# Fields in three families (9, 9, 8) instead of two (14, 12), and a row buffer for each tile

## The edit

The fields are split in three families: a (0 to 8), c (9 to 17) and b (18 to 25). The first block of rows of `pairs` holds all products within one family and a row of ones (45 + 45 + 36 + 1 = 127 rows); it is multiplied with all 27 thirds. The second block holds the 18 single fields of a and c and the 81 products of one a with one c field (99 rows); it is multiplied with the thirds 18 to 26 alone, which is 36 columns of `diag` for a slot instead of 108. The second block goes first. The 81 mixed products are one DVE instruction. Matmuls with folded weights are 26 + 8 for a tile instead of 44, and those of the first layer (`w1p`, `w1x`) are 2 + 2 instead of 2 + 4. The gathered rows have a buffer for each tile instead of two in turn, and GpSimd waits for nothing between gathers. Fields arrive in parts of 9, 9, 5 and 3 instead of 14, 9 and 3. The folding of the weights is rewritten to match.

```diff
-SPLIT = 14
-BASE = 5
...
-PARTS = [(0, SPLIT), (SPLIT, LATE), (LATE, FIELDS)]
+N_A, N_C, N_B = 9, 9, 8
+C0, B0 = N_A, N_A + N_C
...
+AA_AT, CC_AT = 0, triangle(N_A)
+BB_AT = CC_AT + triangle(N_C)
+ONE_ONE = BB_AT + triangle(N_B)
+ROWS1 = ONE_ONE + 1
+SINGLES = N_A + N_C
+ROWS2 = SINGLES + N_A * N_C
+ROWS = ROWS1 + ROWS2
+THIRDS2 = THIRD - B0
+PER_BANK2, PER_BANK1 = 8, 4
+RUNS2, RUNS1 = SLOTS // PER_BANK2, SLOTS // PER_BANK1
+RUNS = RUNS2 + RUNS1
...
+PARTS = [(0, C0), (C0, B0), (B0, 23), (23, FIELDS)]
...
-        emb = sb("emb", [P, 2, FIELDS * EMB])
+        emb = sb("emb", [P, TILES, FIELDS * EMB])
...
             for t in range(TILES):
-                if t >= 2:
-
-                    pool.wait_ge(emb_ready, len(PARTS) * (t - 1))
-                for f in range(FIELDS):
-                    if t:
-
-                        pool.wait_ge(emb_in[f], 16 * t)
...
+                for part, (first, stop) in enumerate(PARTS):
+                    for f in range(first, stop):
...
+            def multiply_mixed():
+
+                shape = [P, N_A, N_C, SLOTS]
+                mixed = pairs[:, :, ROWS1 + SINGLES:ROWS].rearrange("p s (a c) -> p a c s", c=N_C)
+                a_rows = in_psum(0, 0, C0).rearrange("p (a s) -> p a s", s=SLOTS).unsqueeze(2).broadcast_to(shape)
+                c_rows = emb_t[:, C0:B0, :].unsqueeze(1).broadcast_to(shape)
+                return nc.vector.tensor_tensor(mixed, c_rows, a_rows, ALU.mult)
...
+            def multiply_late(n):
+
+                place_fields(n, 2)
+                place_diag(2)
+                multiply_same(2, range(*PARTS[2]))
+                place_fields(n, 3)
+                place_diag(3).then_inc(diag_ready, 1)
+                multiply_same(3, range(*PARTS[3])).then_inc(pairs_ready, 1)
...
             for n in range(1, TILES):
-                multiply_low(n)
+
+                dve.wait_ge(pairs_ready, n)
+                if n == 1:
+
+                    dve.wait_ge(diag_shared, 2)
+                place_fields(n, 0)
+                place_fields(n, 1)
+
+                dve.wait_ge(tri_ready, RUNS * (n - 1) + RUNS2)
+                copy_singles(0)
+                copy_singles(1)
+                multiply_mixed().then_inc(mixed_ready, 1)
+
+                dve.wait_ge(tri_ready, RUNS * n)
+                multiply_same(0, range(*PARTS[0]))
+                multiply_same(1, range(*PARTS[1]))
+                place_diag(0)
+                place_diag(1)
                 add_dense(n - 1)
-                multiply_high(n)
-
+                multiply_late(n)
...
+            def make_triples(n):
+
+                pe.wait_ge(mixed_ready, n + 1)
+                pe.wait_ge(diag_ready, n + 1)
...
+                for run in range(RUNS):
+                    if run == RUNS2:
+                        pe.wait_ge(pairs_ready, n + 1)
+                    if run < RUNS2:
+                        per_bank, first_slot, rows, first_row, thirds = PER_BANK2, run * PER_BANK2, ROWS2, ROWS1, B0
+                    else:
+                        per_bank, first_slot, rows, first_row, thirds = PER_BANK1, (run - RUNS2) * PER_BANK1, ROWS1, 0, 0
+                    width = GROUPS * (THIRD - thirds)
...
                         last = nc.tensor.matmul(
-                            tri_ps[0:ROWS[t], run % BANKS, q * width:(q + 1) * width],
-                            pairs[:, s, START[t]:START[t + 1]],
-                            diag[:, s, :, :].rearrange("p g l -> p (g l)"), start=True, stop=True)
+                            tri_ps[0:rows, run % BANKS, q * width:(q + 1) * width],
+                            pairs[:, s, first_row:first_row + rows],
+                            diag[:, s, :, thirds:THIRD], start=True, stop=True)
                     last.then_inc(tri_ready, 1)
 
             def make_z(n):
...
+                pe.wait_ge(tri_used, n * RUNS + RUNS2)
+                for l in range(N_B):
+                    nc.tensor.matmul(z_ps, fold2_t[0:ROWS2, l, :], triples2[0:ROWS2, l, :], start=(l == 0), stop=False)
+                nc.tensor.matmul(z1_ps, w1p[0:ROWS2, 1, :], triples2[0:ROWS2, N_B, :], start=True, stop=False)
+
+                pe.wait_ge(tri_used, n * RUNS + RUNS)
+                nc.tensor.matmul(z1_ps, w1p[0:ROWS1, 0, :], triples1[0:ROWS1, ONE, :], start=False, stop=False)
+                for l in range(FIELDS):
+                    if l == B0:
+
+                        pe.wait_ge(stack_made, n + 1)
+                        for m in range(STACKS):
+                            last = nc.tensor.matmul(z1_ps, w1x[:, m, :], stacked[:, m, :],
+                                                    start=False, stop=(m == STACKS - 1))
+                        last.then_inc(z_ready, 1)
+                    last = nc.tensor.matmul(z_ps, fold1_t[0:ROWS1, l, :], triples1[0:ROWS1, l, :],
+                                            start=False, stop=(l == FIELDS - 1))
                 last.then_inc(z_ready, 1)
```

More of the change, by code:

```diff
@@ L68, with groups @@
 VECS = B2_AT + 1
-W2_PIECES = [(SPLIT, FIELDS), (BASE, SPLIT), (0, BASE)]
-EARLY, MOST = 4, 12
+W2_PIECES = [(0, 8), (8, 16), (16, FIELDS)]
 APART = 128
[L78 to L90, removed]
-PARTS = [(0, SPLIT), (SPLIT, LATE), (LATE, FIELDS)]
-def pairs_with(j):
[L96 to L100, removed]
+def groups(first, stop, size):
+    return [(a, min(a + size, stop)) for a in range(first, stop, size)]
+SAME_FOLDS = groups(0, FIELDS, 4)
+CROSS_FOLDS = [groups(0, C0, 2), groups(C0, B0, 2), groups(B0, FIELDS, 2)]
+FOLDS = len(SAME_FOLDS) + sum(len(g) for g in CROSS_FOLDS)
+A_FOLDED = len(SAME_FOLDS) + len(CROSS_FOLDS[0])
+C_FOLDED = A_FOLDED + len(CROSS_FOLDS[1])
+B_THIRDS, AC_THIRDS, MIXED = groups(B0, FIELDS, 4), groups(0, B0, 4), groups(0, N_B, 4)
+PARTS = [(0, C0), (C0, B0), (B0, 23), (23, FIELDS)]
+PLACE = {0: (0, 0), 1: (1, 0), 2: (0, N_A), 3: (1, N_C)}
+def pairs_with(j):
+    first, at = (0, AA_AT) if j < C0 else (C0, CC_AT) if j < B0 else (B0, BB_AT)
+    return at + triangle(j - first), first
 def build(nc, ids, tables, vecs, dense, w1, w2, wt1, wt2, out):
@@ L129, in build @@
         ident = sb("ident", [P, P])
[L130 to L133, removed]
+        w1s = sb("w1s", [H, ROWS1])
+        v_a = sb("v_a", [H, CROSS_A])
+        v_c = sb("v_c", [H, CROSS_C])
+        v_b = sb("v_b", [H, CROSS_B])
         w1q = sb("w1q", [H, STACKS, 4, QUAD])
@@ L175, in build @@
         vecs_in = sem("vecs_in")
-        emb_in = [sem(f"emb_in{f}") for f in range(FIELDS)]
+        emb_in = [[sem(f"emb_in{t}_{part}") for part in range(len(PARTS))] for t in range(TILES)]
         ident_made = sem("ident_made")
+        blank = sem("blank")
         cleared = sem("cleared")
@@ L220, in build, with in_psum, spread_diag @@
         WARM_UP = 16
[L221 to L247, removed]
+        W1_BANK = FOLDS % BANKS
+        def in_psum(part, first, stop):
+            bank, base = PLACE[part]
+            at = base - PARTS[part][0]
+            return emb_ps[:, bank, (first + at) * SLOTS:(stop + at) * SLOTS]
+        def spread_diag(copy, first, stop, placed):
+            for g in range(GROUPS):
                 rows = slice(EMB * g, EMB * (g + 1))
@@ L316, in _, with both_ways @@
             last.then_inc(w1s_made, 1)
-            dve.wait_ge(w1c_made, 1)
-            dve.wait_ge(cleared, 1)
[L319 to L326, removed]
+            def both_ways(dst, rows, cols):
+                return nc.vector.tensor_tensor(dst, w1_sb[:, rows, cols],
+                                               w1_sb[:, cols, rows].rearrange("h j i -> h i j"), ALU.add)
@@ L381, in place_fields @@
-            def place_fields(n, part, and_diag=True):
-                first, stop = PARTS[part]
-                for f in range(first, stop):
-                    dve.wait_ge(emb_in[f], 16 * (n + 1))
-                nc.vector.transpose(in_psum(first, stop), emb[:, n % 2, first * EMB:stop * EMB]).then_inc(emb_placed, 1)
+                    n_i = j + 1 - i
+                    other = in_psum(part, j, j + 1).unsqueeze(1).broadcast_to([P, n_i, SLOTS])
+                    last = nc.vector.tensor_tensor(rows_of(at, n_i), emb_t[:, i:j + 1, :], other, ALU.mult)
@@ L463, in _ @@
-            for turn in range(2):
-                if turn:
-                    dve.wait_ge(added, 1)
-                for l in range(MIDDLE):
-                    for c in range(MIDDLE):
-                        if (l > c) == turn:
-                            row = pairs_with(SPLIT + max(l, c))[0] - START[HIGH] + min(l, c)
-                            dst = fold_t[HIGH][:, MID_STOP:FIELDS, row]
-                            let_pool_read()
-                            last = nc.vector.tensor_tensor(dst, dst, middle[:, l, c, :], ALU.add)
-                last.then_inc(added, 1)
@@ L487, in _ @@
-            last.then_inc(added, 1)
-            dve.wait_ge(added, 4)
-            for i in range(1, SPLIT):
-                a, j = slice(0, min(i, BASE)), slice(max(i, BASE), SPLIT)
```

(164 more changed lines are left out.)

364 lines of the change are left out of this document (111 added, 253 removed).

## The computation

```python
def _cin_layer(x_prev, x0, W, b):
    return jnp.einsum('bik,bjk,hij->bhk', x_prev, x0, W) + b[None, :, None]

e = jnp.stack([tbl_0[ids[:, 0]], ..., tbl_25[ids[:, 25]]], axis=1)   # 512 x 26 x 32
x1 = _cin_layer(e, e, W1, b1)
x2 = _cin_layer(x1, e, W2, b2)
z = jnp.sum(jnp.concatenate([x1, x2], axis=1), axis=-1)               # 512 x 256
h = jnp.concatenate([z, dense_ctx], axis=1)
h = jnp.maximum(h @ W_top1 + b_top1, 0.0)
h = jnp.maximum(h @ W_top2 + b_top2, 0.0)
y = h @ W_top3
```

## The kernel as it stood

| what | us |
|---|---|
| median of 3 runs (174.02 to 174.21) | 174.2 |
| the profiled execution's own time | 174.63 |
| its span | 172.8 |
| PE busy (88%) | 151.6 |
| DVE busy (65%) | 112.3 |
| ACT busy (56%) | 97.3 |
| POOL busy (58%) | 99.9 |
| the gathers' share of the chain that ended last (POOL) | 33% |
| `triples` matmuls on PE, 512 instructions | 51.6 |
| matmuls with `fold` on PE, 352 instructions | 40.0 |
| products of the same half on DVE, 104 instructions | 46.4 |
| mean granted TensorE clock, as a share of full speed | 0.961 |

### Profiler output for the unedited kernel

The page is one execution under the profiler, slowest core; times in us unless marked ns, Lnnn a source line. Parts: engine busy times, 40 slices in busy tenths (PEclk is TensorE's granted clock), DMA queues, the critical chain, the costliest instruction groups (busy, mean ns, idle before and its releaser), DMA issues.

```text
span 172.8 us, 3612 instructions
## 1 busy us (share of the span) xinstructions
PE 151.6 (88%) x1274; PEld 144.9 (84%) x1274; DVE 112.3 (65%) x473; ACT 97.3 (56%) x218; POOL 99.9 (58%) x111
## 2 busy tenths in 40 slices
PE   6899999446998999669999986899999669999984
PEld 6889996346997999659999984899999569999983
DVE  1684699999998994499379519962990899000010
ACT  2069988694795930228996012699901149991021
POOL 5777777777777777777777777777776000000000
PEclk9999999555899999999999999999999999999999
DMA  5980100010000100001000101000100000000000
GB/s 122 363 287 13 21 11 15 14 13 17 11 15 15 19 12 15 12 13 17 11 15 11 15 11 15 13 15 12 14 12 13 2 0 0 0 6 0 4 0 0
DMA packets 5343, 5.09 MB, mean 29 GB/s; under 512 B 2353, under 2 KB 4529, under 8 KB 5330
## 3 DMA queue, kind: packets, MB, share of 16 engines
q0 software_dynamic: 3360, 1.72, 6.7%
q1 hardware_dynamic: 1906, 3.15, 5.4%
q10 hardware_dynamic: 64, 0.07, 0.2%
HBM read 4.93 MB, written 0.00 MB: 29 GB/s over the span
## 4 chain that ended last, share of the span: by engine, by line
PE 42%; POOL 33%; issue 13%; DVE 6%; DMA 3%; ACT 1%; DVEq 0%; POOLq 0%
POOL emb L287 33%; PE tri_ps L640 17%; PE zh_ps L652 17%; PE h_ps L682 3%; DVE diag L249 3%; DMA emb<-in_tbl,idx 2%; PE zy_ps L662 2%; DMA idx<-in_ids 1%; DVE pairs L362 1%; ACT triples L796 1%; PE tri_ps L682 1%; PE zy_ps L657 1%; DVE emb_ps L386 1%; PE zh_ps L700 1%; DVE pairs L378 1%
## 5 line engine op out<-in xcount | busy, mean ns | idle before, releaser
L287 POOL DMA_INDIRECT emb<-in_tbl,idx x104 | 98.5, 947 | 32.3 <-issue 31.4
L796 ACT COPY triples<-tri_ps 112x352 f32<-112x352 f32 (+1 forms) x64 | 50.1, 862 | 8.9 <-PE tri_ps L640 8.8
L640 PE MATMUL tri_ps<-diag,pairs 128*112 128x108 f32 (+1 forms) x512 | 51.6, 263 | 2.9 <-DVE diag L249 2.5
L640 PEld LDWEIGHTS tri_ps<-diag,pairs 128*112 128x112 f32 (+1 forms) x512 | 50.6, 178 | 4.3 <-issue 3.3
L362 DVE TENSOR_TENSOR pairs<-emb_t,emb_ps 128x32 f32<-128x32 f32 (+6 forms) x104 | 46.4, 595 | 0.4
L652 PE MATMUL zh_ps<-triples,fold 106*128 106x128 f32 (+1 forms) x352 | 40.0, 275 | 0.0
L652 PEld LDWEIGHTS zh_ps<-triples,fold 106*128 106x128 f32 (+1 forms) x352 | 39.6, 192 | 0.0
L249 DVE COPY diag<-emb_ps 32x288 f32<-32x288 f32 (+2 forms) x42 | 18.2, 432 | 1.2
L812 ACT ACTIVATE z_sb<-zh_ps,b2x 128x128 f32<-128x128 f32 x4 | 1.5, 368 | 26.1 <-PE zh_ps L652 26.1
L533 DVE TENSOR_SCALAR h_sb<-tri_ps,vec_sb 128x128 f32<-128x128 f32 x2 | 0.6, 345 | 20.6 <-PE tri_ps L682 20.6
L577 PE MATMUL tri_ps<-w1s,w_sb 128*128 128x184 f32 x52 | 12.6, 324 | 0.0
(11 more groups left out here) (99 smaller groups left out, 158.5 us busy)
## 6 DMA issues: line engine op xcount, KB each, us to landing
emb<-in_tbl,idx POOLq DMA_INDIRECT x104, 2.4
wt_sb<-in_W_top SPq DMA_DIRECT2D x2, 512.0 KB, 8.5
w_sb<-in_L_rec_W SPq DMA_DIRECT2D x1, 768.0 KB, 6.0
w_sb<-in_L_rec_W SPq DMA_DIRECT2D x1, 576.0 KB, 7.1
w_sb<-in_L_rec_W SPq DMA_DIRECT2D x1, 338.0 KB, 4.6
w_sb<-in_L_rec_W SPq DMA_DIRECT2D x1, 320.0 KB, 7.5
idx<-in_ids SPq DMA_DIRECT2D x1, 52.0 KB, 2.3
dense_sb<-in_dense_ctx ACTq DMA_DIRECT2D x1, 32.0 KB, 2.1
```

The lines of the kernel that those rows point to most:

```text
L287: nc.gpsimd.indirect_dma_start(out=emb[:, t % 2, col:col + EMB], out_offset=None, in_=tables[f], in_offset=bass.IndirectOffsetOnAxis(ap=id ...
L640: last = nc.tensor.matmul(tri_ps[0:ROWS[t], run % BANKS, q * width:(q + 1) * width], pairs[:, s, START[t]:START[t + 1]], diag[:, s, :, :]. ...
L796: nc.scalar.copy(dst[:, r * PER_BANK:(r + 1) * PER_BANK, :, :], tri_ps[0:ROWS[t], run % BANKS, 0:PER_BANK * GROUPS * THIRD].rearrange("p ( ...
```

## Forecast, written ahead of the run

TensorE and gathers run side by side, and DVE, waiting for field 17, decides the rest: triples 6.7 us later, 2.7 us less behind them, 4 us slower, 178.2 us; with a possible clock loss 179.3 us, range 176.0 to 183.5.

## Timing with the edit

Slower: a run takes 8.9% more time than it did.

The changed kernel takes 190.38 us (188.84 to 190.64, 4 runs), against 174.2 us before. The ratio of the two sets of runs is 1.0895, 95% interval 1.0863 to 1.0927 (the two medians alone give 1.093). It is 16.2 us slower, four times the 4 us that the timetable of the prediction gave, and outside its range. The profiled execution of the changed kernel took 190.58 us, with a span of 188.8 us at a mean granted TensorE clock of 0.818 (before: 172.8 us at 0.961).

What follows compares the result with a forecast made beforehand.

Steps and rivals of the forecast that it cites:

- the timetable of the prediction: Whole kernel: last triples start 6.7 us later, 2.7 us less behind them, so 4 us slower: 178.2 us.
- The cost of narrow matmuls at full clock: Triples on TensorE: the wider operand sets the time, so 5.6 + 7.2 = 12.8 us, as before.
- The 2.7 us less behind the triples: TensorE behind the triples: 12 of 50 matmuls go, at 10.01 us for 88 records, 2.7 us less for a tile.
- The clock: the step that failed: TensorE, last tile: if the clock is granted at 0.50 after idling, triples lose 2 to 4 us more; 179.3 us taken.
- The idle stretch that was foretold: TensorE behind layer 1: idle for some 5 us, after which the clock might be granted at 0.50.
- DVE's wait for field 17: DVE, last tile: nothing starts before field 17, four gathers later, at 124.8; triples start at 146.9, 6.7 us later.
- The term that was mis-sized: Gathers on GpSimd: one each 1.25 us, never waiting for a buffer; the last still starts near 132.3.
- DVE's own terms: DVE, last tile: transpose 0.9, singles 1.15, mixed products 5.1, same-family 5.7, diagonal 3.7 us, ending at 141.4.
- The row buffers: Gathers on GpSimd: it never waited for a buffer, so the row buffers change nothing.

## Looking back

### Why the prediction was right in direction and wrong in size

- **The main cause.** The block of 99 rows is multiplied with only 36 moving columns, and TensorE's granted clock was at half (1.2 GHz) for 10 to 14 us of each of the last three tiles; in the last two it fell 3 us into that block, though the engine had no gap. Each tile's triples took 17.7 us and more instead of 12.7. DVE may not overwrite the products before those triples are made, so its work, and with it the next tile's triples, came later too: 33.6 us from tile to tile instead of 31.5. With that block multiplied by all 108 columns again, and nothing else changed but how the sums lie in PSUM and are copied, the kernel took 182.0 us instead of 190.4. The kernel before, given 36 columns in one of its blocks and nothing else, went from 174.3 to 191.9 us (one run).
- **The cost of narrow matmuls at full clock: right.** The prediction said that weight columns set their time, so that the triples stay at 12.8 us. At full clock they took 12.90 us, and 13.25 us with 108 moving columns above the 99 weight columns.
- **The 2.7 us less behind the triples: right.** From the first matmul with folded weights to the end it was 17.2 us instead of 19.8.
- **The clock: the step that failed.** The prediction took the triples to stay at full clock whatever their width. It said only that an idle stretch of some 5 us behind layer 1 might bring the clock down, in the last tile alone, for 2 to 4 us, and allowed 1.1 us of it in its figure. In the changed kernel that stretch was 1.4 us, as before, because the slowed TensorE was itself late (DVE waited 1.09 us for it before the sum). The clock was full through it and fell 0.7, 3.1 and 3.6 us after the narrow block had begun, in the tiles 1, 2 and 3. In tile 0 it was low before the triples began, and stayed so for 17 us of them; with 108 columns it was back after 4 us. With its sparse stretches filled by useless matmuls the kernel took 182.6 us, so they do help to bring the fall about, but the kernel before had the same stretches at full clock. The narrow block cost 10.2 us by the spans (188.8 against 178.6 with the wide block, in the profiled executions); by the medians it is 8.4 us.
- **The idle stretch that was foretold: real, but not what cost the time.** With the wide block it appeared, 5.4 and 4.3 us long behind layer 1 of the tiles 0 and 1, and the clock fell in it. The last tile had 1.65 us of it and a full clock, and its triples waited for DVE alone, which had worked without a pause since the landing of field 17.
- **The Trainium skill** says, in "TensorE: Matmul & The Clock Gate", section "Part 1: The HAM clock gate", that the clock follows how busy TensorE has been. That agrees with the fall in the idle 4.3 us of the run with the wide block. It does not foretell this case, where the traces show the fall at a busy time of 2.00 of 2.00 us; the measurement decides.
- **DVE's wait for field 17: right in kind, short by about 2 us.** The prediction let the last tile's first 18 fields land at 124.8 and its triples start at 146.9 instead of 140.2. With the wide block they landed at 126.8 (in the changed kernel at 128.0) and the triples started at 148.3. The term that was mis-sized is the gathers: it was taken that they run as before, but they were busy 2.0 us longer in all with the wide block and 3.1 us longer in the changed kernel. One gather near 8.4 us took 2.2 us instead of 0.94, and the rest was lost during the additions of the folding. Why is open: in a run of the kernel before with narrow matmuls, whose gathers and folding are unchanged, they were busy 1.8 us longer too. DVE's own terms held (5.0 us for the mixed products, 5.6 for the same-family ones, 3.7 for the diagonal). With 27 gathers left out, so that the fields 9 to 17 of tiles 1 to 3 need not be waited for and all later ones land earlier, the kernel with the wide block took 170.6 us and had a pace of 29.0 us a tile.
- **The row buffers: right.** GpSimd had 31.4 us of "issue" between its gathers before and after, so that no wait for a buffer was there to be taken away.

What stays open: at what point a run of narrow matmuls lowers the clock, and how much the work in front counts. In the kernel with filled stretches the clock stayed full in two tiles of three, and fell in the one before which TensorE had stood idle for 3.4 us. In the kernel before with a narrow block it fell although 6.5 us of wide matmuls came first. The runs that left out sums or gathers were made once each.

### What to carry to other kernels

Fewer moving columns save little where the weight columns already set the time (12.90 us instead of 13.25 for a tile here), and they can cost the clock of everything around them: before cutting columns, compare the two widths, and afterwards look at the granted clock beside PE's busy share. A work split that takes work off TensorE can cost more than it saves when the engine behind the gathers has to wait for more fields before it may begin (here 2.6 us saved behind the last triples, which with the wide block started 8.1 us later): count from the landing of the last field that the first product needs.

### What the runs showed of the hardware that was not expected

- The granted clock fell to 0.50 while PE and its weight loads were busy without a gap, in matmuls of 99 or 106 weight and 36 moving columns: 3.1 and 3.6 us after the first of them in the last two tiles of the changed kernel, 3.3 to 4.4 us after it in three tiles of the kernel before with such a block.
- Nor did such matmuls bring a low clock back. In tile 0 it returned 17 us after the first of them in the changed kernel and 14 us after it with filled stretches, both times in the block behind them; with 108 moving columns it returned after 4 us, and after 6 us in the kernel with fewer gathers.
- More arithmetic was faster: 108 instead of 36 moving columns in that block took the kernel from 190.4 to 182.0 us, and 36 useless matmuls of 128x128 in all took it to 182.6 us.
- Gathers on GpSimd that ran during additions of folded weights on DVE took 1.04 to 1.87 us in the changed kernel, against 0.94 elsewhere. In the kernel before, such additions left them at 1.03 us or less, so the cause is not shown.
